# An in-chunk inverse solved by substitution on VectorE: operands in PSUM, the inverse turned by VectorE, work around it reordered

### What does this kernel compute?

```python
def step(S, x):
    qt, kt, vt, bt, gt = x
    S = S * jnp.exp(gt)[..., None, None]
    kv = jnp.einsum('bhk,ebhkv->ebhv', kt, S)
    delta = (vt[None] - kv) * bt[..., None]
    S = S + kt[None, :, :, :, None] * delta[..., None, :]
    ot = jnp.einsum('bhk,ebhkv->ebhv', qt * scale, S)
    return (S, ot)
...
core = jnp.einsum('ble,eblhv->blhv', w_full, o)
gate = _silu((h @ Wg).reshape(Bs, Ls, H, DV))
core = core * jax.lax.rsqrt(jnp.mean(core * core, axis=-1, keepdims=True) + 1e-05)
core = core * o_norm_weight * gate
return core.reshape(Bs, Ls, VDIM) @ Wo
```

### What was edited?

The operand `Ab` of the substitution lies in PSUM (two banks as one tile, `wide`), and so does the product of each step (in bank 0). TensorE turns three of the four blocks straight into it; VectorE turns the first one itself, and no engine copies it. At the end VectorE turns `Xb` into `Xf` with one transpose over all partitions, in place of TensorE's turning and the evictions; ScalarE then moves one block of it. `XT`'s zero fill goes from GpSimd to ScalarE, cut to the three parts that no one else writes, and is put ahead of the evictions of the turned keys `kd`; so does the copy of `dbeta`, from VectorE. GpSimd's products with `MT` no longer wait for the substitution. The keys of two chunks are turned ahead of `Ab`, and the two halves of the gate's projection stand around the first pair of query-key products; it is evicted with Copy, and Silu and the norm's weight are applied inside the recurrence. Matmuls of zeros run from row 14 on (two a row up to 23, then one), with eight after the last row. The 64x64 products are interleaved, and the first chunk is solved ahead of the last two chunks' products.

```diff
+        wide = ctx.enter_context(nc.psum_tensor("wide", [P, B * B], F32))
+        bank += [wide[:, 0:512], wide[:, 512:1024]]
...
+        Ab = wide[:, :].rearrange("p (t s) -> p t s", t=B)
...
-        Ab = F_c[:, :].rearrange("p (t s) -> p t s", t=B)
...
-        prodb = F_b[:, 0:B * B // 4]
...
     @block.gpsimd
-            g.wait_ge(S["scan"], HEADS)
-            g.memset(XT[:, :, :], 0.0).then_inc(S["zeroed"], 1)
-
-
-            g.wait_ge(S["xrow"], B - 1)
             for h in range(HEADS):
                 g.wait_ge(S["qk"], h + 1)
                 g.tensor_tensor(MT[:, h, :], MT[:, h, :], qks[h], ALU.mult).then_inc(S["mt"], 1)
...
     @block.tensor
+            pe.wait_ge(S["kkb"], POOLED)
+            keys_tm(0)
+            keys_tm(1)
+            pe.wait_ge(S["crow"], PAIR_HEADS)
             pe.wait_ge(S["at_pool"], POOLED)
             pe.wait_ge(S["at_dve"], HEADS - POOLED)
             for t in range(B):
-                for q in range(NB):
...
+                for q in range(1, NB):
+                    r = block_rows(q)
+                    last = mm(bank[4 + t // 16][r, (t % 16) * B:(t % 16 + 1) * B], AT[r, :, q * B + t], ident[r, r],
                               start=True, stop=True)
...
+            last.then_inc(S["ab_ps"], 1)
+            pe.wait_ge(S["scan"], HEADS)
+            keys_tm(2)
+            keys_tm(3)
+
+            pe.wait_ge(S["at_dve"], HEADS - POOLED)
+            proj_chunk(fm(F_a), U_DG, bank[7], "dg_ps", 0)
+            pe.wait_ge(S["kd"], 2)
+            pair_products(0, 1, QK_BANKS, "qk_ps")
+            pe.wait_ge(S["kd"], 3)
+            proj_chunk(fm(F_a), U_DG, bank[6], "dg_ps", 1)
+            pe.wait_ge(S["kd"], PC)
+            for j in range(1, PAIR_HEADS):
+                pe.wait_ge(S["qk"], 2 * j - 1)
                 pair_products(j, 1, QK_BANKS, "qk_ps")
...
             for t in range(B):
-                if t >= B // 2:
-                    if t == B // 2:
-                        pe.wait_ge(S["qk"], HEADS)
-                    keep_clock(0, 2 if t < 26 else 1)
+                if t >= 14:
+                    keep_clock(1, 2 if t < 24 else 1)
                 if t:
                     pe.wait_ge(S["xrow"], t)
...
-            for blocks, at in (((0, 2), 6), ((1,), 2)):
-                for s_ in range(B):
-                    for q in blocks:
-                        r = slice(q * B, (q + 1) * B)
-                        last = mm(bank[at + s_ // 16][r, (s_ % 16) * HC:(s_ % 16 + 1) * HC], Xb[r, :, s_], ident[r, r],
-                                  start=True, stop=True)
-                    if s_ % 16 == 15:
-                        last.then_inc(S["xf_ps"], 1)
-
-            pe.wait_ge(S["xf"], 4)
+            keep_clock(1, 8)
+            pe.wait_ge(S["at_pool"], POOLED)
+            pe.wait_ge(S["xf"], 1)
...
-            for c in range(PC):
+            pe.wait_ge(S["xf"], 2)
+            for c in range(2):
                 pe.wait_ge(S["x21"], c // 2 + 1)
...
+                    last = low_product(c, h)
                 last.then_inc(S["t64_ps"], 1)
-                if c:
-                    x64(c - 1)
-            x64(PC - 1)
-            keep_clock(2, 3)
+            pe.wait_ge(S["x21"], 2)
+            pe.wait_ge(S["xt32"], 4)
+            for c in range(2):
+                pe.wait_ge(S["t64"], c + 1)
+                for h in range(HEADS):
+                    low = low_product(c + 2, h)
+                    high = high_product(c, h)
+                low.then_inc(S["t64_ps"], 1)
+                high.then_inc(S["x64_ps"], 1)
...
+            pe.wait_ge(S["xt0"], 1)
+            solve(0)
+            for c in range(2, PC):
+                pe.wait_ge(S["t64"], c + 1)
+                pe.wait_ge(S["xt64"], c - 1)
+                for h in range(HEADS):
+                    last = high_product(c, h)
+                last.then_inc(S["x64_ps"], 1)
...
     @block.scalar
+            A(dbeta[:, :, :].rearrange("p c h -> p h c"),
+              MT.rearrange("p h (c t) -> p h c t", c=PC)[:, :, :, P - 1], ACT.Copy).then_inc(S["dbeta"], 1)
             act.wait_ge(S["dbeta"], 1)
+            for rows_, cols_ in ((slice(2 * B, P), slice(0, 2 * B)), (slice(B, 2 * B), slice(0, B)),
+                                 (slice(3 * B, P), slice(2 * B, 3 * B))):
+                n = cols_.stop - cols_.start
+                ins = A(XT[rows_, :, cols_], zer[rows_, 0:n].rearrange("p (o t) -> p o t", o=1)
+                        .to_broadcast([rows_.stop - rows_.start, HC, n]), ACT.Copy)
+            ins.then_inc(S["xt0"], 1)
...
-            silu(6, 7, T_d, "dg_ps")
...
+            copy2(T_d, bank[7], bank[6], "dg_ps", "dg")
...
+            A(Xf[B:2 * B, :, B:2 * B], Xf[B:2 * B, :, 0:B], ACT.Copy).then_inc(S["xf"], 1)
...
+                if c == 0:
+                    act.wait_ge(S["dg"], 2)
+                    for n in range(NC):
+                        A(tm(T_d)[:, n, :], tm(T_d)[:, n, :], ACT.Silu).then_inc(S["silu"], 1)
+                if c == 1:
+                    table(ACT.Sqrt, 3)
...
     @block.vector
+            signal(V.transpose(Ab[0:B, :, :], AT[0:B, :, 0:B].rearrange("p n t -> p t n")), "ab", 1)
+            dve.wait_ge(S["ab_ps"], 1)
             dve.wait_ge(S["zeroed"], 1)
+
             for s_ in range(B - 1):
                 rest, w_ = B - 1 - s_, s_ + 1
-                part = prodb[:, 0:rest * w_].rearrange("p (t c) -> p t c", t=rest)
+                part = bank[0][:, 0:rest * w_].rearrange("p (t c) -> p t c", t=rest)
                 link(V.tensor_tensor(part, Ab[:, s_ + 1:B, s_:s_ + 1].to_broadcast([P, rest, w_]),
                                      Xb[:, s_:s_ + 1, 0:w_].to_broadcast([P, rest, w_]), ALU.mult))
                 signal(V.tensor_tensor(Xb[:, s_ + 1:B, 0:w_], Xb[:, s_ + 1:B, 0:w_], part, ALU.subtract), "xrow", s_ + 1)
...
+            V.transpose(Xf[:, :, 0:B].rearrange("p n s -> p s n"), Xb.rearrange("p t s -> p s t")).then_inc(S["xf"], 1)
...
+                if c == 1:
+                    dve.wait_ge(S["silu"], 8)
+                    for n in range(NC):
+                        link(V.tensor_tensor(tm(T_d)[:, n, :], tm(T_d)[:, n, :], row(R_ON), ALU.mult))
```

More of the change, by code:

```diff
@@ L87, in build @@
         S = Sems()
-        bank = [ctx.enter_context(nc.psum_tensor(f"bank{i}", [P, 512], F32)) for i in range(8)]
+        bank = [ctx.enter_context(nc.psum_tensor(f"bank{i}", [P, 512], F32)) for i in range(4)]
+        wide = ctx.enter_context(nc.psum_tensor("wide", [P, B * B], F32))
+        bank += [wide[:, 0:512], wide[:, 512:1024]]
+        bank += [ctx.enter_context(nc.psum_tensor(f"bank{i}", [P, 512], F32)) for i in (6, 7)]
+        Ab = wide[:, :].rearrange("p (t s) -> p t s", t=B)
         ring = sb("ring", [P, SLOTS * UNIT])
@@ L246, in build @@
         KK_BANKS = (2, 3, 6, 7, 2, 3, 6, 7)
-        QK_BANKS = (2, 3, 0, 1, 2, 3, 0, 1)
+        QK_BANKS = (2, 3, 1, 2, 3, 1, 2, 3)
+        KT_BANKS = (2, 3, 6, 1)
+        X64_BANKS = (5, 0, 5, 0)
         POOLED = 6
@@ L260, in permT, with block_rows @@
             return split[:, 2, p * N:(p + 1) * N]
+        def block_rows(q):
+            return slice(q * B, (q + 1) * B)
         def diagonal_block(q, half):
-            r = slice(q * B, (q + 1) * B)
+            r = block_rows(q)
             return (XT[r, :, q * B + 16 * half:q * B + 16 * half + 16],
[L266 to L271, removed]
+                    bank[2 + half][r, :].rearrange("p (t n) -> p n t", n=HC))
         def t32_block(qe, g_):
@@ L480, in keep_clock, with low_product, high_product @@
                     mm(bank[b][:, :], zer[:, 0:P], zer[:, :], start=True, stop=True)
-            def x64(c):
+            def low_product(c, h):
                 lo, hi = slice(0, 2 * B), slice(2 * B, P)
[L485 to L492, removed]
+                return mm(bank[(6, 7, 2, 3)[c]][hi, h * DH:(h + 1) * DH], AT[lo, c * HEADS + h, hi],
+                          Xf[lo, c * HEADS + h, :], start=True, stop=True)
+            def high_product(c, h):
+                lo, hi = slice(0, 2 * B), slice(2 * B, P)
+                return mm(bank[X64_BANKS[c]][lo, h * DH:(h + 1) * DH], Xf[hi, c * HEADS + h, :],
+                          XT[hi, c * HEADS + h, hi], start=True, stop=True)
             def open_bank(b):
@@ L749, in _, with keys_tm @@
                     .then_inc(S["crow_ps"], 1)
+            def keys_tm(c):
+                for j in range(FC):
+                    last = tp(bank[KT_BANKS[c]][:, j * P:(j + 1) * P], kp[:, j, 0, c * P:(c + 1) * P], ident[:, :])
+                last.then_inc(S["ktm_ps"], 1)
+            pe.wait_ge(S["kkb"], POOLED)
+            keys_tm(0)
+            keys_tm(1)
+            pe.wait_ge(S["crow"], PAIR_HEADS)
             pe.wait_ge(S["at_pool"], POOLED)
@@ L753, in _ @@
             for t in range(B):
-                for q in range(NB):
-                    r = slice(q * B, (q + 1) * B)
```

(110 more changed lines are left out.)

### Where does the old version spend its time?

How to read it: one execution, slowest core, us unless ns; L and a number is a source line. 1 busy time by engine, 2 the same in 40 slices (tenths; PEclk the granted TensorE clock), 3 DMA queues, 4 the chain that set the end, 5 groups by cost and what they waited for, 6 DMA issues and landing times.

```text
span 367.3 us, 6383 instructions
## 1 busy us (share of the span) xinstructions
PE 338.9 (92%) x2617; PEld 240.9 (66%) x2627; DVE 209.8 (57%) x546; ACT 113.5 (31%) x244; POOL 58.2 (16%) x76
## 2 busy tenths in 40 slices
PE   4599989899999999999999999989799999899995
PEld 3458686667778635769645446755654799898842
DVE  6656876587979563332134899248699642224241
ACT  5254463111101201122102445844496131111220
POOL 4500000000010000000003000846300794000000
PEclk9999999999999999999999899999999855579999
DMA  6996320333240303320000000000000000000001
GB/s 248 399 417 255 130 86 2 115 103 128 63 167 1 114 0 116 125 103 2 0 0 0 3 0 0 2 1 2 4 1 4 4 4 2 2 0 2 0 2 57
DMA packets 4159, 24.43 MB, mean 67 GB/s; under 512 B 857, under 2 KB 985, under 8 KB 1442
## 3 DMA queue, kind: packets, MB, share of 16 engines
q1 hardware_dynamic: 4130, 24.02, 17.5%
HBM read 23.50 MB, written 0.52 MB: 65 GB/s over the span
## 4 chain that ended last, share of the span: by engine, by line
PE 78%; DVE 13%; ACT 4%; issue 3%; DMA 1%; POOL 0%; SPq 0%; DVEq 0%; POOLq 0%; ACTq 0%
PE bank L423 20%; PE bank L437 9%; PE bank L509 7%; PE bank L480 3%; DVE T_n L1490 3%; DVE F_b L1488 3%; PE bank L872 3%; PE bank L560 2%; PE bank L606 2%; PE bank L795 2%; PE bank L634 2%; PE bank L637 2%; PE bank L829 2%; PE bank L490 2%; PE bank L840 2%
## 5 line engine op out<-in xcount | busy, mean ns | idle before, releaser
L423 PE MATMUL bank<-ring,F_a 128*128 128x512 f32 x160 | 73.6, 610 | 2.1 <-ACT F_a L932 1.8
L423 PEld LDWEIGHTS bank<-ring,F_a 128*128 128x128 f32 x160 | 30.3, 196 | 36.1 <-issue 33.3
L509 PE MATMUL bank<-split 128*128 128x256 f32 x168 | 28.6, 320 | 9.1 <-ACT split L941 4.9
L509 PEld LDWEIGHTS bank<-split 128*128 128x128 f32 x168 | 24.0, 209 | 13.2 <-DVE split L1232 8.2
L304 POOL TENSOR_TENSOR rstd<-mv,mhalf 128x1 f32<-128x1 f32 x12 | 6.6, 551 | 132.5 <-DVE mv L1144 132.2
L932 ACT ACTIVATE F_a<-bank 128x512 f32<-128x512 f32 x8 | 4.8, 597 | 57.6 <-PE bank L401 57.6
L437 PE MATMUL bank<-F_a,ring 128*128 128x256 f32 x96 | 21.5, 380 | 0.0
L480 PE MATMUL bank<-zer 128*128 128x512 bf16 x68 | 18.4, 388 | 2.4 <-issue 1.1
L437 PEld LDWEIGHTS bank<-F_a,ring 128*128 128x128 f32 x96 | 18.0, 190 | 2.8 <-issue 0.5
L941 ACT ACTIVATE split<-dst,ewl 128x256 fp32r<-128x256 bf16 x34 | 15.9, 500 | 1.0 <-DVE dst L1230 0.8
L509 PE MATMUL bank<-many 128*128 128x256 f32 x104 | 15.4, 296 | 0.0
(11 more groups left out here) (332 smaller groups left out, 649.3 us busy)
## 6 DMA issues: line engine op xcount, KB each, us to landing
ring<-in_weights SPq DMA_DIRECT2D x20, 1024.0 KB, 4.9
rows<-in_rows SPq DMA_DIRECT2D x1, 1548.0 KB, 13.5
xs<-in_x SPq DMA_DIRECT2D x1, 512.0 KB, 3.8
out<-xs SPq DMA_DIRECT2D x2, 256.0 KB, 2.0
gw<-in_gw SPq DMA_DIRECT2D x1, 184.0 KB, 13.5
ws<-in_ws SPq DMA_DIRECT2D x1, 128.0 KB
edge_i<-in_edges SPq DMA_DIRECT2D x1, 34.0 KB, 1.9
ew<-in_edge_weights SPq DMA_DIRECT2D x1, 34.0 KB, 1.9
```

What stands on the lines that cost most here:

```text
L423: last = mm(b[:, :], act[:, k, c * P:(c + 1) * P], wslot(u)[:, k, :], start=(k == 0), stop=(k == FC - 1))
L509: last = mm(bank[b][:, c * N:(c + 1) * N], held[:, 0, c * P:(c + 1) * P], held[:, 1 + part, :], start=False, stop=False, skip_group_check= ...
```

### How long did it take before?

| | before |
|---|---|
| time, median of 3 | 373.69 us (371.23 to 373.89) |
| the profiled execution's own time | 369.01 us, span 367.3 us |
| busy, share of the span | PE 92%, PEld 66%, DVE 57%, ACT 31%, POOL 16% |
| chain that ended last, by engine | PE 78%, DVE 13%, ACT 4%, issue 3% |
| mean granted TensorE clock of the core | 0.948 |

### Faster or slower?

The kernel now needs 3.1% less time.

The changed kernel took 360.48 us, the median of four executions (359.32 to 361.31); the kernel before, run beside it, 372.46 us (368.97 to 373.89). The ratio is 0.969, with a 95% interval of 0.961 to 0.977. The profiled execution of before (369.01 us) is at the short end of its executions, so the two traces, 367.3 and 358.6 us of span, hold 8.7 of the 12.0 us between the medians; the rest lies in longer executions of before that no trace shows. One execution further down, 367.74 us with the new order of the products alone, was in a slower state of the chip, and the ratio given there leaves it out.

A forecast was written before the change was run, and what follows sets the result against it. The prediction took one chain to set the end: VectorE's substitution, the inverse's extraction through TensorE, two doubling levels, the recurrence. Its terms, 1.8 - 1.5 + 6 + 2 + 1.5 = 9.8 us less, gave 363.9 us, range 356 to 370.5.

The forecast's parts named there:

- extraction of the inverse: From the substitution's last step to the inverse's first use: VectorE transpose and fillers take 2 us, 6 us less.
- lead-in of the substitution: Before the first substitution step: a quarter of the transposes moves to VectorE, ScalarE's eviction goes, about 1.8 us less.
- operands in PSUM: In the substitution: 62 instructions with an operand or output in PSUM, 25 ns each, 1.5 us more.
- 64x64 products, first solve, clock: In the doubling: interleaving and early first solve give 2 us, a possibly postponed clock fall 1.5 us.
- strongest other side: In the substitution: GpSimd's products stretch steps by 60%, 12 us added, 376 us; slower by over 1% had chance 0.07.

### Why was the prediction right, and for which part not?

The forecast was 363.9 us with a range of 356 to 370.5; 360.48 was measured. The sum came out, its terms did not: the extraction of the inverse brought 6.2 us less than forecast and the 64x64 products 5.5 us more. That the time lies in the range is luck in so far as these two errors cancelled.

| term | forecast, us | in the traces, us |
|---|---|---|
| lead-in of the substitution | 1.8 less | 0.05 more |
| operands in PSUM | 1.5 more | 0.08 more |
| from the last step to the inverse's first use | 6 less | 0.2 more |
| 64x64 products, first solve, clock | 3.5 less | 9.0 less |

The 32x32 products between the last two rows took 0.7 us more and all that stands behind the first state product 0.8 us less; no term was given to either.

**The main cause of the measured gain is the interleaving of the two kinds of 64x64 products**, by the time that it saves itself and by the clock that comes back with it. Put into the old kernel alone, with nothing else, it took 364.8 against 372.6 us; with the first chunk's early solve, and without the three fillers behind the products, 363.5 against 373.0; and the changed kernel with the old order of the products took 368.6, so that 8.1 of its 12.0 us were gone. From the first 64x64 product to the end of the first state product it is 20.7 us before, 11.7 after, and 19.6 in the changed kernel with the old order.

The prediction gave this term 2 us for the order and 1.5 for the clock, saying that the shorter run of tiny matmuls may postpone the clock's fall. This is the term that was mis-sized, and by the clock above all: the order's own part came near its 2 us. Four things are in the 9.0 us:

- **The interleaving itself, 1.8 us.** The two kinds use different rows and columns of the array. A group is the eight products of one kind for one chunk, 16 instructions in the trace. Behind a group of its own kind it takes 1.71 us at half clock, and four groups, whole groups of the two kinds in turn, took 5.4 us in the old order, since neighbours of different kinds overlap at their ends. Interleaved one by one the four took 3.5 us at half clock in the old kernel with the interleaving alone (3.1 in the changed kernel, the last 0.6 of it at full clock). The Trainium skill, "TensorE: Matmul & The Clock Gate", Part 3 (Packing small matmuls), states that matmuls at different tile positions run concurrently and that matmuls keep program order. The trace agrees: a neighbour of the other kind shares the time, one of the same kind does not.
- **The clock, 4.1 us.** It was back at full 6.1 us behind the first product, and not 23.5. For the two last groups (2.0 for 3.4 us), the solve (1.93 for 3.32) and the state product (1.10 for 2.07) that is 3.7 us, and the end of the interleaved groups has the other 0.4. In all four kernels with interleaved products it came back 6 to 9 us behind the first of them, in both without it 21 to 24 us behind, whatever fillers stood ahead; each has one trace. That the interleaving brings it back is shown; what in it does so is not. A later fall, which the prediction had in mind, is not what the order gives: in the old kernel with the new order the clock fell at 291.3 us, as before (291.4), and in the changed kernel without the fillers of the substitution already at 284.5.
- **Fillers and eviction, 2.1 us.** The three fillers behind the products went (1.4 us with their wait), and ScalarE's eviction of the first solve (0.7 us), which the state product had to wait for, now runs beside products. These are read from the trace of before and were not measured by themselves.
- **A stop of TensorE, 1.0 us.** It stood behind the first two instructions of the 64x64 products before and stands ahead of the first (0.8 us) after, so it only moved to the 32x32 products.

**The step that failed** is the largest term: that one VectorE transpose and the fillers beside it leave some 2 us between the last step and the inverse's first use. VectorE's part is right (2.0 us of transpose). What the prediction left out is TensorE's work on the rows. Its first row moved from 276.2 to 281.2 us: the query-key products ahead of it, with the gate's projection around the first pair, ended 3.7 us later (at 279.9), and the rows now wait 1.2 us more, until the last of these products is evicted. From row 14 on each row has fillers in front of it, 0.73 and then 0.51 us a row, so TensorE could not catch up: the last row came at 293.5, 6 us behind VectorE, with 1.9 us of fillers after it. Without these fillers, and with the rows begun as late, the first use came at 288.5, 2.15 us behind VectorE's last step, and the kernel took 353.2 us. The extraction's gain is there, and the fillers spent it.

**The lead-in** was to be 1.8 us shorter, because a quarter of TensorE's 32x32 transposes moves to VectorE and ScalarE's eviction goes. The start moved by nothing. The 192 transposes that are left took 4.08 us, where 256 had taken 4.05; at full clock 65 started in a microsecond, against 85 before. The four blocks use different rows and columns of the array and stand next to each other in the program, so it fits that they shared the time and that leaving one out freed none; this was not tested by itself. The 0.55 us that the eviction's end did bring went into a later begin of the transposes (0.34 us) and into a stop in their midst that nothing in the profile ended (1.46 us, and 1.24 before, which the prediction had counted as transposes).

**The PSUM term** was too dear: the 62 steps took 23.45 us, against 23.37, and their means are 349 and 339 ns against 343.

**The strongest other side**, GpSimd's products stretching the steps of the substitution, did not happen: GpSimd worked beside them for most of the time from 272 us on, and the longest step took 432 ns against 428 before. Whether this needs the operands in PSUM was not tried.

Of the 12.0 us between the medians, 3 remain that the traces do not hold. The three kernels with the old lead-in spread over some 5 us (before 368.97 to 374.25, the two with only the products' order changed 360.88 to 365.86 and 361.56 to 366.96), the three with the new one over 2 us or less (359.32 to 361.31, 368.26 to 369.00, 352.55 to 353.40). A narrower spread at the low end fits the rest. One long execution has a trace, the 366.96 us with the interleaving alone: there the transposes of the lead-in stopped twice, the granted clock was 0.50 from 257.7 to 271.4 us, and the first 64x64 product came 5.2 us later than in the trace of before. So the lead-in can make such a difference; which edit narrows the spread stays open.

### What carries over to other kernels?

Small matmuls that use different rows and columns of the array belong next to each other in program order: two independent groups of 64x64 products cost about one when they alternate (3.5 us for four groups, where one takes 1.71), and here the granted clock came back with them. The other side of it: taking one of four such neighbours out saved nothing here (4.08 us for three quarters of the transposes, 4.05 for all). A filler matmul between the steps of a dependent chain is only free while its engine is ahead of the chain; see which engine reaches the last step last, and price the clock by a stage that runs at both levels. Here the 32x32 products took 7.6 us with 3.5 us of full clock and 6.8 us without, since TensorE's work got shorter but stopped twice. A gain found on one engine is spent at once if a second engine has to walk the same steps later and slower.

### What did the runs show of the hardware?

- VectorE's transpose of 128x1024 float32 elements in 32x32 blocks took 1.97 to 2.00 us, and one of 32x1024 elements (into PSUM) 1.89 us: a quarter of the partitions took nearly as long. The source is read with a stride in each.
- ScalarE's copy of 32 strided elements (`dbeta`) took 0.25 us; on VectorE, beside GpSimd's fill, the same copy took 2.98.
- TensorE's sequences of tiny matmuls stop without a releaser in the profile. In the execution of the old kernel with the interleaving alone the lead-in's transposes did so twice, for 1.67 and 1.93 us, and the substitution started at 266.7 in place of 263.8:

```profile
258.14 2.04 PE L756 MATMUL bank<-ident,ring 32*32 32x32 f32 x127 [1.32 <-DVE ring L1492]
261.86 2.07 PE L756 MATMUL bank<-ident,ring 32*32 32x32 f32 x128 [1.67 <-issue]
265.86 0.21 PE L756 MATMUL bank<-ident,ring 32*32 32x32 f32 x1 [1.93 <-issue]
```

The queue that the profile marks as loading instructions moved 16 KB at 259.6 us and again at 263.4, some 0.5 us ahead of the two stops, and the changed kernel's stops at 260.6, 298.4 and 302.0 have such a transfer 1.4 to 1.5 us ahead of them. Loading of instructions is thus a candidate; it was not tested, and other such transfers had no stop behind them.
